# Norm roots on ScalarE as exp of half a log, and unread TensorE products between attention and router steps

### What does this kernel compute?

```
h = patches(x) @ W_tok;  h = concat([cls, h])            # 16 images x 37 tokens, width 256
# attention, 16 heads of 16, 4 key/value heads, causal
q, k, v = projections(layernorm(h))
q = q / (norm(q, axis=-1) + 1e-6);  k = k / (norm(k, axis=-1) + 1e-6)
h = h + softmax(mask(rope(q) @ rope(k).T / 4)) @ v @ Wproj.T
# 8 experts, the best 2 of each token, and one shared expert
xt = layernorm(h);  logits = xt @ gate_w.T
idx = top_k(logits + beta, 2);  probs = sigmoid(logits[idx])
out = h + sum(probs * expert[idx](xt)) + shared_expert(xt)   # silu(x@g) * (x@u) @ d
```

### What does the change do?

The head norm's root moves from GpSimd to ScalarE: a logarithm, then an exponential with scale 0.5, and one activation table set is named ahead of the steps. In the groups whose router step stands before the shared expert's first silu, the sigmoid is made from exp(-x), an addition and a reciprocal; in the others it stays a tanh. The factor 0.5 moves from the expert tiles' compare into the sigmoid. Ahead of seven kinds of TensorE steps, from the last embedding to the shared expert, two products of the identity with itself are written to bank 0, where nothing reads them. The table of times is new throughout; four of its rows stand here.

```diff
 TIMES = {
-    "qk_root": [15.84, 22.07, 29.63, 37.65, 48.44, 55.79],
-    "qk_inverse": [16.93, 23.19, 30.51, 38.53, 50.01, 57.06],
-    "attn_t": [37.81, 45.17, 55.06, 63.42, 71.23, 79.17],
-    "gate_up": [73.21, 75.35, 77.51, 79.47, 87.13, 89.79, 91.47, 94.03],
+    "qk_root": [15.84, 23.21, 29.69, 39.69, 52.11, 59.00],
+    "qk_inverse": [16.47, 23.92, 30.32, 40.32, 52.74, 60.02],
+    "attn_t": [39.96, 43.72, 56.02, 62.76, 73.38, 78.88],
+    "gate_up": [74.16, 77.22, 79.18, 83.40, 88.48, 91.14, 92.82, 95.38],
...
+KEEP_BUSY = ("score", "out_t", "attn_t", "project", "ffn_t", "logits", "place")
+
+def has_tanh(g):
+    return TIMES["sigmoid"][g] > TIMES["silu"][0]
...
-                elif step == "qk_root":
-                    pool.wait_ge(norm2_ready, g + 1)
-                    if g >= 1:
-                        pool.wait_ge(qkn_ready, g)
-                    nc.gpsimd.tensor_tensor(root[0:n], norm2[0:n], half_power[0:n], ALU.pow).then_inc(root_ready, 1)
...
+            nc.scalar.preload_act_table_set("natural_log_exp_and_others")
...
+                elif step == "qk_root":
+
+                    act.wait_ge(norm2_ready, g + 1)
+                    if g >= 1:
+                        act.wait_ge(root_ready, g)
+                    nc.scalar.activation(log2[0:n], norm2[0:n], ACT.Ln).then_inc(log_ready, 1)
+                    act.wait_ge(log_ready, g + 1)
+                    if g >= 1:
+                        act.wait_ge(qkn_ready, g)
+                    nc.scalar.activation(root[0:n], log2[0:n], ACT.Exp, scale=0.5).then_inc(root_ready, 1)
...
-                elif step == "tanh":
+                elif step == "sigmoid":
                     act.wait_ge(logit_ready, 2 * g + 2)
-                    nc.scalar.activation(half_tanh[0:n, g], logits[0:n, g], ACT.Tanh, scale=0.5).then_inc(tanh_ready, 1)
+                    if has_tanh(g):
+                        nc.scalar.activation(e_logit[0:n, g], logits[0:n, g], ACT.Tanh, scale=0.5).then_inc(e_ready, 1)
+                    else:
+                        nc.scalar.activation(e_logit[0:n, g], logits[0:n, g], ACT.Exp, scale=-1.0).then_inc(e_ready, 1)
...
                 elif step == "coefs":
-                    dve.wait_ge(tanh_ready, g + 1)
+                    dve.wait_ge(e_ready, g + 1)
                     dve.wait_ge(chosen_ready, g + 1)
 
-                    note(nc.vector.scalar_tensor_tensor(disp[0:n, g, AT_COEF:AT_TOK], half_tanh[0:n, g], 1.0,
-                                                        chosen[0:n, g], ALU.add, ALU.mult), step, g)
+                    if has_tanh(g):
+                        settle(nc.vector.tensor_scalar(sigmoid[0:n], e_logit[0:n, g], 1.0, 0.5, ALU.add, ALU.mult))
+                    else:
+                        settle(nc.vector.tensor_scalar(one_more[0:n], e_logit[0:n, g], 1.0, None, ALU.add))
+                        settle(nc.vector.reciprocal(sigmoid[0:n], one_more[0:n]))
+                    note(nc.vector.tensor_tensor(disp[0:n, g, AT_COEF:AT_TOK], sigmoid[0:n], chosen[0:n, g], ALU.mult),
+                         step, g)
...
-                    nc.vector.tensor_scalar(select[b][:], token_ids[:], xs[i % XS][:, AT_TOK:AT_TOK + 1], 0.5,
-                                            ALU.is_equal, ALU.mult).then_inc(select_ready, 1)
+                    nc.vector.tensor_scalar(select[b][:], token_ids[:], xs[i % XS][:, AT_TOK:AT_TOK + 1], None,
+                                            ALU.is_equal).then_inc(select_ready, 1)
...
+            def keep_busy():
+
+                for _ in range(2):
+                    nc.tensor.matmul(banks[0][:, 0:P], id_sb[:], id_sb[:], start=True, stop=True, skip_group_check=True)
+
+            bank_free = [False]
             for step, g in ORDER:
                 n = tokens_of(g) if g < GROUPS else 0
+                if step == "gate_up":
+                    bank_free[0] = False
+                if step in KEEP_BUSY and bank_free[0]:
+                    pe.wait_ge(h_ready, GROUPS)
+                    keep_busy()
...
                     embed(g, 1).then_inc(embedded, 1)
+                    if g == GROUPS - 1:
+                        bank_free[0] = True
```

More of the change, by code:

```diff
@@ L75 @@
 TIMES = {
[L76 to L81, removed]
-    "mask_copy": [9.58],
-    "ln_apply": [10.52, 13.74, 18.74, 25.98, 34.41, 41.10],
-    "norm_t": [11.44, 15.96, 25.50, 34.06, 40.75, 49.67],
@@ L85 @@
[L85 to L89, removed]
-    "qk_root": [15.84, 22.07, 29.63, 37.65, 48.44, 55.79],
-    "qk_inverse": [16.93, 23.19, 30.51, 38.53, 50.01, 57.06],
-    "qk_apply": [17.63, 24.11, 31.03, 39.05, 50.53, 58.66],
-    "turn": [18.66, 24.71, 31.63, 39.65, 53.59, 59.69],
@@ L94 @@
[L94 to L105, removed]
-    "attn_t": [37.81, 45.17, 55.06, 63.42, 71.23, 79.17],
[L107 to L124, removed]
-    "gate_up": [73.21, 75.35, 77.51, 79.47, 87.13, 89.79, 91.47, 94.03],
-    "silu": [75.71, 77.24, 79.25, 81.21, 88.87, 91.53, 94.19, 96.15],
-    "mid": [76.22, 77.80, 79.76, 81.72, 89.38, 93.04, 94.72, 96.73],
@@ L128 @@
[L128 to L136, removed]
+    "embed_a": [5.58, 8.80, 12.02, 16.54, 20.50, 25.82],
+    "embed_b": [6.91, 10.13, 14.65, 17.87, 22.46, 29.90],
@@ new lines @@
+    "ln_add": [8.30, 11.52, 16.04, 19.26, 24.49, 31.43],
+    "ln_stats": [8.74, 11.96, 17.04, 19.70, 25.43, 31.87],
+    "ln_mean": [9.21, 12.43, 18.01, 20.17, 27.01, 32.34],
+    "ln_root": [9.49, 12.71, 20.29, 21.26, 27.71, 33.71],
+    "mask_copy": [9.58],
+    "ln_apply": [10.52, 13.74, 22.07, 26.58, 35.63, 44.37],
+    "norm_t": [11.44, 15.96, 25.55, 34.80, 44.02, 52.76],
+    "norm_copy": [11.79, 16.39, 26.50, 35.50, 44.72, 54.71],
+    "qkv": [13.33, 19.18, 27.13, 37.03, 48.86, 56.49],
@@ new lines @@
+    "qk_square": [14.73, 20.71, 28.53, 38.43, 50.42, 57.89],
+    "v_copy": [15.20, 21.79, 29.00, 38.90, 50.89, 58.36],
+    "qk_sum": [15.26, 21.57, 29.11, 38.96, 51.53, 58.42],
+    "qk_root": [15.84, 23.21, 29.69, 39.69, 52.11, 59.00],
+    "qk_inverse": [16.47, 23.92, 30.32, 40.32, 52.74, 60.02],
+    "qk_apply": [17.49, 24.91, 30.91, 40.91, 53.33, 60.61],
+    "turn": [18.09, 25.51, 31.51, 41.51, 54.71, 61.44],
+    "split_w": [20.08, 21.16, 22.03, 24.02, 24.67, 25.32],
+    "rotate": [20.37, 27.91, 33.79, 43.79, 57.31, 63.72],
@@ new lines @@
+    "split_lo": [20.87, 22.50, 23.22, 25.88, 27.21, 28.41],
+    "heads_t": [21.81, 31.21, 38.35, 47.91, 59.67, 66.65],
+    "q_copy": [22.66, 31.94, 39.14, 48.65, 60.40, 67.85],
+    "k_copy": [23.76, 32.51, 41.16, 49.79, 60.97, 68.44],
+    "score": [24.10, 28.45, 32.85, 35.58, 42.27, 46.00, 50.35, 54.57, 61.31, 65.20, 68.98, 72.01],
+    "exp": [25.95, 26.87, 30.24, 30.81, 34.38, 34.95, 37.11, 37.68, 43.80, 45.09, 47.53, 48.10, 52.84, 53.94, 56.10, 57.02, 62.84, 64.13, 66.73, 67.30, 71.29, 71.59, 72.81, 73.11],
@@ new lines @@
+    "value": [31.86, 39.00, 51.80, 58.71, 69.70, 73.68],
+    "o_copy": [32.90, 40.24, 53.39, 59.75, 70.74, 74.24],
+    "out_t": [34.30, 40.87, 54.02, 60.38, 71.51, 75.82],
+    "attend": [34.88, 41.45, 54.71, 61.13, 72.55, 76.40],
+    "attn_t": [39.96, 43.72, 56.02, 62.76, 73.38, 78.88],
+    "attn_copy": [40.79, 44.35, 56.65, 63.39, 73.76, 79.39],
+    "project": [41.37, 44.80, 57.81, 63.84, 76.32, 80.84],
+    "residual": [42.35, 45.78, 58.92, 64.82, 77.63, 81.91],
+    "ln2_root": [43.71, 46.96, 60.49, 66.00, 78.81, 83.09],
@@ new lines @@
+    "ln2_apply": [44.80, 47.99, 61.88, 67.16, 79.95, 84.23],
+    "ffn_t": [45.70, 48.56, 63.06, 67.67, 81.74, 85.06],
+    "ffn_copy": [46.08, 49.20, 63.76, 68.07, 82.45, 85.57],
+    "ffn_high": [46.47, 50.05, 64.68, 68.70, 82.84, 85.96],
+    "ffn_low": [46.92, 50.58, 66.26, 69.78, 83.49, 86.92],
+    "logits": [47.45, 53.03, 64.74, 68.52, 82.94, 86.19],
+    "read_logits": [48.42, 53.85, 65.92, 69.44, 83.89, 88.35],
+    "top": [48.78, 54.21, 66.66, 70.18, 84.66, 88.71],
+    "onehot": [49.30, 55.46, 67.59, 70.70, 85.18, 89.23],
@@ new lines @@
+    "sigmoid": [49.57, 54.49, 66.34, 69.86, 84.31, 88.77],
+    "coefs": [49.88, 56.04, 68.17, 71.28, 86.22, 89.81],
+    "place": [50.18, 56.32, 68.23, 71.34, 87.48, 90.97],
+    "place_read": [50.98, 56.76, 68.89, 72.00, 87.80, 91.22],
+    "dispatch": [51.61, 57.39, 69.52, 72.64, 88.43, 91.85],
+    "gate_up": [74.16, 77.22, 79.18, 83.40, 88.48, 91.14, 92.82, 95.38],
+    "silu": [75.90, 78.96, 80.92, 85.14, 90.22, 92.88, 95.54, 97.50],
+    "mid": [77.15, 79.47, 81.43, 85.74, 90.73, 94.39, 97.27, 98.01],
@@ L137 @@
+    "mid_high": [77.71, 80.03, 81.99, 86.33, 91.29, 95.97, 97.93, 98.57],
+    "mid_low": [78.73, 80.57, 83.01, 87.32, 95.59, 96.79, 98.49, 99.11],
+    "seed": [82.04, 94.48],
+    "down": [85.36, 86.65, 87.65, 90.14, 97.04, 97.89, 99.05, 100.13],
+    "plan": [91.79],
+    "lane": [94.47, 96.43],
+    "lane_dve": [94.87, 96.07],
+    "turn_x": [99.88, 104.43],
+    "slots_copy": [100.21, 104.76],
 }
@@ L194, in vit_block @@
                               ("tok_raw", [P, N_TOK], F32))
```

(18 more changed lines are left out.)

### Where does the old version spend its time?

How to read it: one execution, slowest core, us unless ns; L and a number is a source line. 1 busy time by engine, 2 the same in 40 slices (tenths; PEclk the granted TensorE clock), 3 DMA queues, 4 the chain that set the end, 5 groups by cost and what they waited for, 6 DMA issues and landing times.

```text
span 226.0 us, 4148 instructions
## 1 busy us (share of the span) xinstructions
PE 194.8 (86%) x1402; PEld 112.1 (50%) x1402; DVE 106.4 (47%) x314; ACT 95.5 (42%) x190; POOL 75.9 (34%) x91
## 2 busy tenths in 40 slices
PE   1789739999696859999999967799999999999982
PEld 1456424445361526468789952235543554355541
DVE  1043735053534554333577634735674467346532
ACT  0212331435332514132532527565576657565331
POOL 7015875466409975424127270111101110000000
PEclk9999985799769995557999999999999999999997
DMA  6999999999000106221701542656434642350003
GB/s 186 285 368 346 352 362 428 423 426 379 24 1 4 43 0 239 83 46 34 282 7 30 123 167 43 219 193 210 152 103 168 212 174 87 145 187 3 0 3 107
DMA packets 13051, 37.54 MB, mean 166 GB/s; under 512 B 2903, under 2 KB 8678, under 8 KB 10598
## 3 DMA queue, kind: packets, MB, share of 16 engines
q1 hardware_dynamic: 10358, 34.42, 42.9%
q0 software_dynamic: 2672, 2.85, 4.8%
HBM read 29.92 MB, written 7.33 MB: 165 GB/s over the span
## 4 chain that ended last, share of the span: by engine, by line
PE 57%; POOL 19%; DMA 7%; issue 7%; DVE 6%; ACT 2%; SPq 0%; POOLq 0%; DVEq 0%
PE bank L1098 27%; POOL root L604 10%; PE bank L1065 8%; PE bank L1131 6%; DMA tok_raw<-w_tok_in 3%; PE bank L1075 3%; POOL routed_rows L626 3%; PE bank L1327 3%; DMA routed_rows<-disp,dest 2%; PE bank L1193 2%; POOL rstd L593 2%; PE bank L1199 2%; POOL rot L611 2%; PE bank L1085 2%; PE bank L1297 2%
## 5 line engine op out<-in xcount | busy, mean ns | idle before, releaser
L1098 PE MATMUL bank<-w_all,xe 128*32 x88 | 39.8, 595 | 2.3 <-DVE h L1040 1.5
L1098 PE MATMUL bank<-gate_up,xe 128*32 128x512 f32 x264 | 39.9, 595 | 0.0
L1075 PE MATMUL bank<-tok_raw,xraw 128*111 128x256 f32 (+1 forms) x72 | 21.6, 452 | 11.2 <-DMA tok_raw<-w_tok_in 6.2
L604 POOL TENSOR_TENSOR root<-norm,half_power 111x20 f32<-111x20 f32 (+1 forms) x6 | 21.8, 3639 | 17.7 <-DVE norm L886 17.7
L639 POOL DMA_INDIRECT xs<-routed_rows,slot_row x11 | 10.7, 969 | 50.0 <-DVE select L1048 32.8
L646 ACT ACTIVATE gate_up<-w_all 128x1024 f32 x23 | 23.9, 1046 | 3.1 <-DVE slot_row L994 1.9
L1075 PEld LDWEIGHTS bank<-tok_raw,xraw 128*111 128x111 f32 (+1 forms) x72 | 13.0, 191 | 18.3 <-DVE h_all L870 7.0
L1098 PE MATMUL bank<-w_all,hT 128*32 x88 | 21.0, 382 | 0.8 <-ACT hT L646 0.8
L1098 PE MATMUL bank<-down,hT 128*32 128x256 f32 x264 | 21.2, 382 | 0.0
L1098 PEld LDWEIGHTS bank<-w_all,xe 128*32 128x32 f32 x88 | 8.8, 110 | 24.0 <-issue 24.0
L841 DVE COPY down<-w_all 128x1024 f32 x22 | 14.4, 697 | 12.3 <-issue 12.3
(11 more groups left out here) (150 smaller groups left out, 379.1 us busy)
## 6 DMA issues: line engine op xcount, KB each, us to landing
w_all<-w_exp_in SPq DMA_DIRECT2D x8, 1536.0 KB, 12.5
gate_up<-w_exp_in SPq DMA_DIRECT2D x10, 1024.0 KB, 4.9
routed_rows<-zeros SPq DMA_DIRECT2D x1, 5304.0 KB, 25.4
xraw<-x_in SPq DMA_DIRECT2D x6, 333.0 KB, 7.1
sh_raw<-w_sh_in SPq DMA_DIRECT2D x1, 1536.0 KB, 10.4
tok_raw<-w_tok_in SPq DMA_DIRECT2D x2, 384.0 KB, 5.4
out_dram<-result SPq DMA_DIRECT2D x2, 296.0 KB, 2.8
rest_raw<-w_qkv_in SPq DMA_DIRECT2D x1, 384.0 KB, 8.2
```

Source lines behind the costliest of these rows:

```text
L604: nc.gpsimd.tensor_tensor(root[0:n], norm2[0:n], half_power[0:n], ALU.pow).then_inc(root_ready, 1)
L1075: last = nc.tensor.matmul(ps_embed(g), xraw[:, g, k, 0:n], tok_w[:, k], start=(k == 0), stop=(k == KF - 1), skip_group_check=True)
L1098: last = nc.tensor.matmul(dst[lane], left(k)[:, lane], first(k) if j == 0 else others[j - 1](k), start=(k == 0), stop=(k == chunks - 1), s ...
```

### How fast was the old version?

| what | before |
|---|---|
| median of 3 runs | 231.05 us (227.74 to 232.14) |
| the profiled execution | 227.74 us, span 226.0 us |
| TensorE busy | 194.8 us, 86% |
| VectorE busy | 106.4 us, 47% |
| ScalarE busy | 95.5 us, 42% |
| GpSimd busy | 75.9 us, 34% |

### What was expected?

It took the stage before 119 us as decisive, paced by waits on GpSimd's power that also lower TensorE's clock. Waits 11 us plus clock 8 minus fillers 4 gave 15 us off 231: 216 us, range 207 to 226.

### What happened to the run time?

Change in run time: -7.0%.

| | before | after |
|---|---|---|
| median | 231.33 us (12 runs) | 213.1 us (12 runs, 210.85 to 215.58) |
| ratio | 1 | 0.930 (0.925 to 0.936) |
| span of the profiled execution | 226.0 us | 209.3 us |
| TensorE busy | 194.8 us | 192.0 us |
| GpSimd busy | 75.9 us | 55.9 us |

The account below looks back on a forecast made before the run.

Parts of the forecast that it names:

- GpSimd's power as the wait that sets the stage's pace: Six token groups before 119 us: six waits on the power, 21.8 us together, with VectorE idle 17.7 us for it.
- the pair with its handover: Head norm's root in each group: two small ScalarE passes replacing GpSimd's power, estimated at 0.6 us including the handover.
- 11 us on the waits: Six groups before 119 us: gain counted from the shorter root, after ScalarE's order and other waits coming forward.
- 8 us on the clock: Slow TensorE stretches before 119 us: fewer gaps, plus fillers in those remaining, keep the clock up for half of them.
- cut 17 us to 11: Root's saving over six groups, 17 us, counted as 11 because ScalarE takes passes in its order and other waits come forward.
- the sum: Whole kernel: 11 + 8 - 4 = 15 us off 231.
- a charge of 4 us: TensorE's fillers: 80 products of 0.15 us, 12 us at full clock, most falling into waits, so 4 us charged.
- the 2.9 us that the prediction let the root save per group: Head norm's root: two ScalarE passes instead of the power save 2.9 us per group, 17 us over six.
- The way to the other side: ScalarE: two 1.28 us table loads per root eat the saving, fillers delay busy TensorE; about 233 us, slower given 0.05.

### Why was the prediction right?

**The short root is the main cause.** The prediction named GpSimd's power as the wait that sets the stage's pace, and this held. With the new order kept and no unread products, moving only the root from GpSimd to ScalarE took the kernel from 228.16 to 207.04 us; the root on ScalarE in the old order, with the new sigmoid and no unread products, gave a ratio of 0.889 to the kernel before. In the kernel before the power took 3.5 us and VectorE waited 17.7 us for it; a logarithm and an exponential take 0.22 us each and VectorE waits 1.6 us. The prediction put the pair with its handover at 0.6 us; the three waits left average 0.5 us.

**About half of its worth is the clock.** The prediction put 11 us on the waits and 8 us on the clock, for root and unread products together. In the pair of kernels without unread products that differ in the root alone, the first expert product starts at 136.7 us with the power and at 113.8 us without: 22.9 us earlier. These are the profiled executions, of 228.28 and 205.36 us. Their windows from 19 us to there, with the power and without, then with the power and the unread products, and last the same window of the changed kernel (length, busy time of PE, PEld, DVE, ACT and POOL, granted clock, DMA share, GB/s):

```profile
19.00:136.70 117.70, 100.55 (x506) 63.45 (x504) 57.72 (x209) 41.60 (x108) 65.77 (x60) 0.83 0.50 176
...
19.00:113.80 94.80, 88.61 (x507) 59.16 (x507) 58.72 (x207) 42.78 (x117) 43.71 (x54) 0.93 0.62 220
...
19.00:133.50 114.50, 102.58 (x648) 74.20 (x647) 56.74 (x207) 41.36 (x107) 64.75 (x60) 0.96 0.52 183
...
19.00:119.50 100.50, 97.99 (x648) 72.89 (x649) 57.91 (x209) 43.59 (x118) 43.55 (x54) 1.00 0.59 208
```

Without unread products TensorE stood still 17.2 us with the power and 6.2 without it, 11.0 us less. Its busy time fell from 100.6 to 88.6 us, 12 us less for the same matmuls. The clock accounts for that: shares of 0.83 and 0.93 are an estimate of 40 and 13 us at the lower level, and 27 us fewer at half speed are worth up to 13 us. Both terms were there. That the waits came out at the forecast's 11 us is partly luck, since it had cut 17 us to 11 without working out by how much; the clock's term was larger than forecast, and the root earned it without the unread products. TensorE's granted clock takes two levels, as the windows show (1.00, and 0.50 in stretches). The Trainium skill, "TensorE: Matmul & The Clock Gate", What's actually happening, gives these as 2.4 and 1.2 GHz, set by how busy the array has been; the traces agree that the lower level is half the upper one.

**GpSimd's freed time was left out of the sum.** The prediction counted, for each group, how much sooner its own root is ready. With the root on ScalarE and an unread power left on GpSimd behind each rotation, the kernel took 216.12 us instead of 207.04: an estimate of 9 us of the gain came from what stands behind the power in GpSimd's list, the layer norms' deviations above all, for which VectorE then waited 6.3 us at the second norm instead of 1.5. This is the same gain of the root divided another way, by GpSimd's list and the norm's own path, and does not add to the halves above.

**The unread products were mis-sized, and they lost time.** The prediction took 80 of them at 0.15 us, 12 us in all, most of it hidden in waits, a charge of 4 us, and credited them with part of 8 us of clock. Its price was that of a transpose, of which four took 0.60 us in the kernel before. An unread product is an f32 matmul of two records, and two of them take 0.61 us at full clock: twice the price. There are 72, TensorE is busy 23.0 us with them, and 18.2 us of that stand on the chain, because with the short root few waits are left for them to hide in. They do hold the clock: 1.00 in the long stage with them and 0.90 without. Without them the kernel took 207.04 us, 6 us less than the changed kernel's 213.1. So some 12 of the 18.2 us come back as other time when they are taken out: TensorE then stands still 3.7 us longer and spends an estimated 13 us at half the clock, which costs 6 to 7 us. With the long root the clock went from 0.77 to 0.96 by them and the time stayed the same within the spread, 228.16 and 227.37 us. There TensorE stood still 5 us less up to the first expert product but was busy 2 us longer: what the clock gave back went into the unread products, and GpSimd's power stayed on the chain.

**The sum came out near in part by errors that cancel.** In medians the measured parts are, from the kernel before, an estimate of 3.5 us for new order and sigmoid (231.61 to 228.16), 21.1 us for the root (to 207.04) and 6.1 us lost by the unread products (to 213.1), 18.5 us together. The prediction's 15 us had nothing for the order, less for the root and less of a charge for the unread products.

**The way to the other side did not open.** Two loads per root, from logarithm, exponential and copies in different activation tables, would have cost 2.6 us of the 2.9 us that the prediction let the root save per group. The kernel after has two table loads in all, as before; the groups by line:

```profile
L680 ACT ACT_TABLE_LOAD x1 | 1.3, 1283 | 0.8 <-PEq L1436 0.8
...
L764 ACT ACT_TABLE_LOAD x1 | 1.3, 1283 | 0.0
```

One stands at the start, at 0.8 us, one at 87.5 us ahead of the shared expert's first silu. The Trainium skill, "ScalarE: Activation LUTs", Table sets: the hidden batching unit, says that `natural_log_exp_and_others` holds both exp and ln, so that one after the other needs a single load; the trace agrees, with all logarithms and exponentials between these two loads of 1283 ns.

**The new order was not in the sum, and was worth a few us at most.** With the long root the new order and the sigmoid alone gave 0.978 of the time before (0.967 to 0.989). With the short root it is open: the ratios are 0.896 with the new order and 0.889 with the old, their intervals overlapping, and the medians 207.04 and 211.36 us point the other way.

### What carries over to other kernels?

Look for an elementwise step that is cheap on paper and long on the engine that has it, count who waits for it, and also what stands behind it in that engine's list: here the two shared the gain, an estimate of 12 and 9 us. Filler products for TensorE's clock are to be priced from a row of the same instruction, since a transpose of the same size took half as long here, and timed with and without once the waits are gone: their price on the chain rises as the gaps close. A higher clock bought with them did not pay in either kernel here: from 0.90 to 1.00 at a loss of 6 us with the short root, from 0.77 to 0.96 for no gain clear of the spread with the long one. Fewer of them, or in fewer places, was not tried.

### What was not expected of the hardware?

In the kernel before, GpSimd's power of 20 elements per partition took 3.54 us on 111 partitions and 3.57 us on 37, and the power of one element per partition 0.57 us. By the root's shapes, and then the deviation's:

```profile
L604 POOL TENSOR_TENSOR root<-norm,half_power 37x20 f32<-37x20 f32 x1 | 3.6, 3570 | 0.0
...
L593 POOL TENSOR_TENSOR rstd<-deviation,minus_half x12: 564/574/686, 13.7 to 115.3; 111x1 f32<-111x1 f32 x10, 37x1 f32<-37x1 f32 x2
```

So the time hardly depends on the number of partitions here and grows with the elements of each: an estimate of (3.54 - 0.57) / 19 = 0.16 us per element, from these two sizes alone. And the clock fell without a long wait: in the run without unread products and with the short root it went from 1.00 to 0.50 at 70 us, with no wait over 1.1 us between 50 and 70 us, after two microseconds in which TensorE was busy 0.67 us in each:

```profile
68.00:69.00 1.00, 0.67 (x7) 0.39 (x5) 0.55 (x4) 0.92 (x3) 0.64 (x2) 1.00 0.89 344
69.00:70.00 1.00, 0.67 (x4) 0.38 (x4) 0.79 (x6) 0.57 (x4) 0.00 (x0) 1.00 1.08 430
70.00:71.00 1.00, 0.92 (x6) 0.90 (x8) 0.74 (x5) 0.45 (x3) 0.00 (x0) 0.52 0.96 406
71.00:72.00 1.00, 1.00 (x6) 0.49 (x7) 0.90 (x7) 0.21 (x1) 0.84 (x1) 0.50 0.30 123
```
